# Rotating the first layer's q and k on GpSimd, and sending the maxima rows through SyncE's queue

**Trace summary.** The page is one execution under the profiler, slowest core; times in us unless marked ns, Lnnn a source line. Parts: engine busy times, 40 slices in busy tenths (PEclk is TensorE's granted clock), DMA queues, the critical chain, the costliest instruction groups (busy, mean ns, idle before and its releaser), DMA issues.

```text
span 1554.6 us, 26942 instructions
## 1 busy us (share of the span) xinstructions
PE 1466.3 (94%) x10398; PEld 816.4 (53%) x10398; DVE 1136.1 (73%) x2546; ACT 846.7 (54%) x1661; POOL 238.8 (15%) x196
## 2 busy tenths in 40 slices
PE   4599989999999999999899999999999999999997
PEld 3345445565556554565445654556455655457444
DVE  7887887776776677757787688867677678785851
ACT  2115544547575755656444465454766576565664
POOL 6211302003021302013011021100302130201000
PEclk9779999999999999999999999999999999999999
DMA  5124040040304003140400503004021300304000
GB/s 184 37 45 83 2 83 2 1 83 2 83 2 83 1 17 67 25 113 2 83 2 1 123 16 73 11 1 83 2 51 34 82 2 2 83 4 107 2 2 28
DMA packets 44094, 66.27 MB, mean 43 GB/s; under 512 B 7328, under 2 KB 18880, under 8 KB 43968
## 3 DMA queue, kind: packets, MB, share of 16 engines
q1 hardware_dynamic: 40800, 63.77, 18.2%
q10 hardware_dynamic: 3168, 0.79, 0.2%
HBM read 9.23 MB, written 4.19 MB: 9 GB/s over the span
## 4 chain that ended last, share of the span: by engine, by line
PE 81%; DVE 9%; ACT 5%; issue 2%; DMA 1%; POOL 1%; ACTq 0%; SPq 0%; POOLq 0%; DVEq 0%
PE WB L1040 24%; PE O L1187 16%; PE WB L1140 15%; PE ST L1165 14%; ACT PT L744 4%; PE ST L1168 3%; PE WB L1143 3%; DVE mxa L978 2%; PE WB L1195 2%; DVE mxb L978 1%; PE WB L1065 1%; DMA KS<-parts 1%; PE WB L1203 1%; DVE attn L1012 1%; PE WB L1106 1%
## 5 line engine op out<-in xcount | busy, mean ns | idle before, releaser
L744 ACT ACTIVATE PT<-ST 128x512 f32<-128x512 f32 (+1 forms) x1216 | 626.3, 581 | 338.4 <-PE ST L1168 258.4
L978 DVE TENSOR_REDUCE mxa<-WB 128x1 f32<-128x512 f32 (+3 forms) x864 | 526.8, 662 | 116.9 <-PE WB L1143 72.2
L1165 PE MATMUL ST<-QS,KS 99*128 99x512 bf16 (+3 forms) x1536 | 433.7, 330 | 16.8 <-ACT PT L744 11.7
L1140 PE MATMUL WB<-KS,QS 96*128 96x512 bf16 (+3 forms) x1536 | 437.0, 333 | 7.9 <-DVE attn L1012 4.6
L1187 PE MATMUL O<-PT,Vaug 128*17 128x512 f32 (+3 forms) x3072 | 287.4, 492 | 5.4 <-ACT PT L744 4.2
L978 DVE TENSOR_REDUCE mxb<-WB 128x1 f32<-128x384 f32 (+3 forms) x352 | 212.7, 633 | 49.8 <-PE WB L1143 49.2
L1165 PEld LDWEIGHTS ST<-QS,KS 99*128 99x128 bf16 x1536 | 147.5, 98 | 170.6 <-ACT PT L744 73.2
L1140 PEld LDWEIGHTS WB<-KS,QS 96*128 96x128 bf16 x1536 | 148.4, 99 | 152.2 <-DVE mxa L978 34.6
L1143 PE MATMUL WB<-negmask,identb 128*128 128x128 bf16 x1024 | 200.8, 223 | 0.0
L1168 PE MATMUL ST<-negmaskT,identb 128*128 128x128 bf16 x1024 | 198.2, 220 | 0.0
L1187 PEld LDWEIGHTS O<-PT,Vaug 128*17 128x17 f32 x3072 | 70.8, 97 | 152.3 <-issue 100.4
(11 more groups left out here) (139 smaller groups left out, 1341.7 us busy)
## 6 DMA issues: line engine op xcount, KB each, us to landing
QS<-parts SPq DMA_DIRECT2D x96, 256.0 KB, 5.0
KS<-parts SPq DMA_DIRECT2D x96, 256.0 KB, 5.0
x<-in_x SPq DMA_DIRECT2D x4, 1024.0 KB, 5.6
out<-x SPq DMA_DIRECT2D x8, 512.0 KB, 2.9
QS<-nmT ACTq DMA_DIRECT2D x32, 24.0 KB
w_q<-in_w_q SPq DMA_DIRECT2D x2, 256.0 KB, 6.1
w_k<-in_w_k SPq DMA_DIRECT2D x2, 256.0 KB, 6.0
cos<-in_cos SPq DMA_DIRECT2D x1, 512.0 KB, 5.2
```

What stands on the lines that cost most here:

```text
L744: act.activation(PT[:, q % PT_SLOTS, j:j + n, 0:wd], src, ACT.Exp, scale=float(SCALE[STAGES[k][1]])).then_inc(exp_done.sem, 1)
L978: dve.tensor_reduce(dst, bank, AX.X, ALU.max).then_inc(emptied, 1)
L1140: mm = pe.matmul(bank[:, q * wd:(q + 1) * wd], QS[0:KR, h + qb * P:h + (qb + 1) * P], KS[0:KR, h + seg * BANK:h + seg * BANK + wd], start= ...
L1165: mm = pe.matmul(ST[:, o + i * wd:o + (i + 1) * wd], KS[0:KM, h + kb * P:h + (kb + 1) * P], QS[0:KM, h + q0:h + q0 + wd], start=True, stop ...
```

**Starting point.**

- time, median of 3 runs: 1558.54 us (1558.43 to 1559.67)
- profiled execution, its own time: 1556.33 us
- its span, first to last instruction: 1554.6 us
- TensorE (PE) busy: 1466.3 us, 94%
- VectorE (DVE) busy: 1136.1 us, 73%
- ScalarE (ACT) busy: 846.7 us, 54%
- GpSimd (POOL) busy: 238.8 us, 15%
- mean granted clock of TensorE: 0.978

**Task.**

```python
def _L0_attn_ref(x, Wq, bq, Wk, bk, Wv, bv, Wo, bo):
    ...
    Q = Q * cos + _rotate_half(Q) * sin
    K = K * cos + _rotate_half(K) * sin
    scores = jnp.einsum('bhqd,bhkd->bhqk', Q, K) / scale
    scores = jnp.where(causal, scores, jnp.float32(-jnp.inf))
    ...
def _L0_ffn_ref(h, Wr, U, V, attr, Wa):    # routed low-rank experts: top 2 of 32, rank 16
    ...
def _L1_attn_ref(x, Wq, Wk, Wv, Wo):       # no rotation, no bias; scores * mask, softmax of scores / T ** 0.5
    ...
x = L0_attn_x
xn = _layernorm(x, axis=-1)
x = x + _L0_attn_ref(xn, ...) + _L0_ffn_ref(xn, ...)
xn = _layernorm(x, axis=-1)
x = x + _L1_attn_ref(xn, ...) + _L1_ffn_ref(xn, ...)
```

**Change tried.**

- Of the first layer's 32 units, 28 are rotated on GpSimd (`rotate`); VectorE keeps units 0 to 3 of stage 0. For such a unit ScalarE copies the bank three times with the bias added: two half copies into `rope_b`, halves exchanged (`halves_exchanged`), and one whole copy to the unit's slot, which empties the bank. GpSimd multiplies the first with sin and the second with cos, and subtracts.
- Units 0 to 3 of stage 0 have a slot each, in PT, which the exponentials use only later (`unit_slot`).
- SyncE issues the transfer of the maxima rows, and each stack transfer is a step of its own in the plan.
- ScalarE writes the ones rows of KS, one head at a time (`ones_below_keys`).
- The bias is added in four quarters, and the all-reduce for the weight scale of the second layer stands behind stage 1's units in the plan.

```diff
...
-STACK_NS = 15000
+STACK = [(i, kind) for i in range(len(Q_PARTS)) for kind in range(2)]
+NSTACK = len(STACK)
...
+ROTATED = [(k, c) for k, (_, l) in enumerate(STAGES) if l == 0 for c in range(NW) if k or c >= NW // 2]
...
+    if step[0] == "qk" and step[1:] in ROTATED:
+        return "act"
...
-    job("dve", ("init", 0), 2400, 60e3, [("sp", ("weights", 1))])
-    job("pool", ("wmax",), 1000, 0.0, [("dve", ("init", 0))])
+    job("dve", ("init", 0), 2400, 60e3, [("sp", ("weights", 1)), ("pool", ("third", 1, NW - 1))])
+    job("pool", ("wmax",), 13000, 60e3, [("dve", ("init", 0))])
...
+                job("act", ("swap", k, c, 0), 690, due, [("pe", ("qk", k, c))] + used)
+                job("act", ("swap", k, c, 1), 690, due, [("pe", ("qk", k, c))] + used)
+                job("act", ("qk", k, c), 690, due, [("act", ("swap", k, c, i)) for i in range(2)] + slot)
+                job("pool", ("rope", k, c), 3850, due, [done])
...
-            job("act", ("send", k, g), 100, -1.0, [("act", ("rows", k, g))] + gone, 3500.0)
+            job("sp", ("send", k, g), 700, -1.0, [("act", ("rows", k, g))] + gone, 3500.0)
...
+            return PT[:, 0, c, :] if k == 0 and c < NW // 2 else proj[:, c % 2, :]
...
+            def send_maxima(k, g):
+                sp.wait_ge(*empty(("rows", k, g)))
                 if k:
...
+                    sp.wait_ge(*st_full.upto(k - 1, (g + 1) * NEX))
+                sp.dma_start(QS[KR:KM, g * GH * T:(g + 1) * GH * T], nmT[0:3 * GH * NT, :]).then_inc(negmax_in.sem, 16)
...
-            pool.memset(KS[KR:KM, :], 1.0).then_inc(ones_ok, 1)
-            pool.wait_ge(ones_ok, 2)
...
+            def rotate(k, c):
+                kind, ot, hf = chunk(c)
+                tok = slice(hf * BANK, (hf + 1) * BANK)
+                done = ROTATED.index((k, c))
+                if done == 0:
+                    pool.wait_ge(w_in["qk"], W_IN["qk"])
+                pool.wait_ge(*empty(("qk", k, c)))
+                pool.tensor_tensor(rope_b[:, :], rope_b[:, :], sin[:, tok], ALU.mult).then_inc(products, 1)
+                pool.tensor_tensor(unit_slot(k, c), unit_slot(k, c), cos[:, tok], ALU.mult).then_inc(products, 1)
+                pool.wait_ge(products, 2 * done + 2)
+
+                pool.tensor_tensor(unit_slot(k, c), unit_slot(k, c), rope_b[:, :], ALU.subtract).then_inc(rotated, 1)
...
+                act.activation(KS[KR:KM, h * T:(h + 1) * T], cos[KR:KM, :], ACT.Exp, scale=0.0).then_inc(keys_ok, 1)
...
+                if (k, c) in ROTATED:
+                    kind, ot, _ = chunk(c)
+                    act.activation(unit_slot(k, c), bank_of(("qk", k, c)), ACT.Identity,
+                                   bias=bcol[:, kind, ot:ot + 1]).then_inc(bank_empty["act"], 1)
+                    return
...
+                act.activation(rope_b[to:to + P // 2, :], bank_of(("qk", k, c))[half, :], ACT.Identity, bias=bcol[half, kind, ot:ot + 1])
...
+                if (k, c) in ROTATED:
+                    act.wait_ge(rotated, ROTATED.index((k, c)) + 1)
+                else:
+                    act.wait_ge(*empty(("qk", k, c)))
...
+                dve.wait_ge(*biased.upto(k, (i // 2 if STAGES[k][1] == 0 else i) + 1))
...
```

More of the change, by code:

```diff
@@ L107, in plan @@
     job("dve", ("gate",), 600, 25e3, [("act", ("wz",))])
-    job("dve", ("init", 0), 2400, 60e3, [("sp", ("weights", 1))])
-    job("pool", ("wmax",), 1000, 0.0, [("dve", ("init", 0))])
+    job("dve", ("init", 0), 2400, 60e3, [("sp", ("weights", 1)), ("pool", ("third", 1, NW - 1))])
+    job("pool", ("wmax",), 13000, 60e3, [("dve", ("init", 0))])
+    for h in range(HEADS):
+        job("act", ("ones", h), 1050, 50e3 + 3e3 * h, [("act", ("second", 0, 3))] + [("act", ("ones", h - 1))] * (h > 0))
     job("dve", ("init", 1), 1200, 62e3, [("pool", ("wmax",))])
@@ L145, in plan @@
             job("act", ("xT", k, i), ac(512), at(0.05 + 0.01 * i), [("pe", ("xT", k, i))])
-        job("pool", ("bias", k), 4600, at(0.1), [("dve", ("norm", k, i)) for i in range(4)]
-            + ([("dve", ("fold",))] if l else [("sp", ("weights", 1))]))
+        for i in range(4):
+            job("pool", ("bias", k, i), 1200, at(0.3 + 0.04 * i), [("dve", ("norm", k, i))]
+                + ([("dve", ("fold",))] if l else [("sp", ("weights", 1))]))
         for c in range(NW):
@@ L160, in plan @@
             gone = [("pe", ("st", k - 1, 2 * ot + 1, NEX - 1))] if k else []
-            job("sp", ("stack", k, ot), STACK_NS, at(0.2) if ot == 0 else at(0.7),
-                [("pool", ("third", k, 4 * ot + 3))] + gone, 3000.0)
+            need = [("pool", ("third", k, 4 * ot + 3))] + gone
+            for n in range(NSTACK):
+                job("sp", ("stack", k, ot, n), 1100, at(0.2) if ot == 0 else at(0.7), need, 3500.0)
+                need = [("sp", ("stack", k, ot, n))]
         xt = [("act", ("xT", k, i)) for i in range(4)] + [("sp", ("weights", 1))]
@@ L237, in plan @@
                 free += [("pe", ("st", o // NEX // NG, o // NEX % NG, o % NEX)) for o in last_u]
-                job("pe", ("st", k, g, u), mm(n * w, 1) + 60 * n * (kb >= 4 * half), due, [("act", ("send", k, g))] + free, PE_LAG)
+                job("pe", ("st", k, g, u), mm(n * w, 1) + 60 * n * (kb >= 4 * half), due, [("sp", ("send", k, g))] + free
+                    + ([("act", ("ones", (g + 1) * GH - 1))] if k == 0 and u == 0 else []), PE_LAG)
                 v = PVS.index((half, kb))
@@ L282, in plan @@
             cost, due, after, lag = jobs[eng, step]
-            also = [a for a in jobs[emptier(step), step][2] if a != (eng, step) and a[1][0] != "split"]
+            also = jobs[emptier(step), step][2]
+            also = also + [b for a in also if a[1][0] == "swap" for b in jobs[a][2]]
+            also = [a for a in also if a != (eng, step) and a[1][0] not in ("split", "swap")]
             jobs[eng, step] = (cost, due, after + also, lag)
@@ L466, in build @@
         suffix_ok = Signal(sem("suffix_ok"), 6)
+        products, rotated = sem("products"), sem("rotated")
         negmax_parts = Signal(sem("negmax_parts"), NG)
@@ L563, in load_weights @@
                     load_weight("rest", n)
-            run = {"load": load_x, "weights": load_weights, "stack": send_stack, "store": store}
+            run = {"load": load_x, "weights": load_weights, "stack": send_stack, "send": send_maxima, "store": store}
             for s in ORDER["sp"]:
@@ L643, in later_terms @@
                                    e_all[:, g, :].unsqueeze(2).broadcast_to([P, GH * NT, VA]), ALU.mult).then_inc(ev_ready.sem, 1)
-            run = {"wmax": largest_weight, "bias": bias, "rest": first_rest, "third": third_part,
+            run = {"wmax": largest_weight, "bias": bias, "rope": rotate, "rest": first_rest, "third": third_part,
                    "suffix": suffix_sum, "ev": later_terms}
@@ L762, in attention_turned @@
                                ACT.Copy).then_inc(bank_empty["act"], 1)
-            run = {"wz": gate_exp, "sqrt": square_root, "xT": tokens_turned, "first": first_part, "second": second_part,
-                   "moe": gates, "gT": hidden_turned, "send": send_maxima, "e": later_scale, "exp": exponentials,
-                   "ocopy": outputs_copied, "aT": attention_turned, "qk": projected, "v": values, "later": later_sums,
+            run = {"wz": gate_exp, "ones": ones_below_keys, "sqrt": square_root, "xT": tokens_turned, "first": first_part, "second": second_part,
+                   "moe": gates, "gT": hidden_turned, "e": later_scale, "exp": exponentials,
+                   "ocopy": outputs_copied, "aT": attention_turned, "qk": projected, "swap": halves_exchanged, "v": values, "later": later_sums,
                    "rows": maxima_turned}
@@ L867, in projected @@
                 dve.wait_ge(*full(("qk", k, c)))
-                if c >= 2:
+                if c >= 2 and (k or c >= NW // 2 + 2):
                     dve.wait_ge(*part3.upto(k, c - 1))
```

105 lines of the change are left out of this document (59 added, 46 removed).

**Outcome.** Run time went down by 1.5%.

The changed kernel takes 1534.35 us (1533.37 to 1535.84, 4 runs), the kernel before 1558.49 beside it (1558.18 to 1559.67): 24.1 us less, a ratio of 0.9845 [0.9827, 0.9862]. Forecast were 1531 us and a range of 1511 to 1548. The profiled execution took 1535.84 us, 1.5 more than the median.

A forecast was written before the change was run, and what follows sets the result against it. The prediction took TensorE's work plus its waits as the bound, the largest wait ahead of the first scores. From 1556.3 us it took 19 for the opening and 7 for the stages, 1530.3, stated as 1531; range 1511 to 1548.

The forecast's parts named there:

- The opening, 19 us: Time before the first scores: first scores 12 us earlier plus 7 to 8 for work done early, bounded 13 to 24.
- Step (a): Opening: ones rows leave GpSimd, a 9.64 us instruction shrinks to 0.17, steps up to the rotations come 9.4 us earlier.
- step (b): Opening: own slots let four rotations follow each other; stack transfers start near 36.7 us, 33.5 earlier.
- Step (c): Opening: transfers take 12.2 us to issue, about 5 to land, at 54 us; gating hidden, else about 3 us.
- Step (d): Opening, from first maxima on: maxima and split end at 78 us, first scores at 109, 12 earlier than 121.15.
- The sum: Whole kernel: 1556.3 - 19 - 7 = 1530.3 us, stated as 1531 because the median stands 2.2 us above the profiled execution.
- The stages, 7 us: Three stages preparing a first-layer stage: rotations leaving VectorE give 2.5 us in each; upper bound 23, lower below nothing.
- rival 2: Gating in the stages: GpSimd and VectorE contend for SBUF, costing 6 us a stage or 18; 1537 to 1548 us; chance 0.13.
- ScalarE's copies, hidden: Stages: three copies of 0.6 us a unit, 14.4 us a stage, leave ScalarE 61% busy, so they cost nothing.
- rival 3: Scores: ScalarE's queue holds TensorE 3 us at each of 24 units, 72 us in all, 1609 us; chance 0.05.
- SyncE's sends, and the all-reduce behind stage 1's units, nothing: Sends: no cost unless late, then 17 us each; all-reduce: GpSimd idle there, at worst delays only stage 2's folded weights.

**Why the prediction was right, point by point.**

**The opening, 19 us.** Near in size by the medians: the run without the stages' rotations is 18.8 us faster than the kernel before. In part that is luck. In the traces (the table by stage) its opening and stage 0 together are 23.6 us shorter, not 19: the first scores come 11.5 us earlier, where I had 12, and stage 0 is 12.1 us shorter, where I had 7 to 8 for what is done early. The later stages are 8.2 us longer, which I had at nothing.

The parts are shared out otherwise than I said, too. Step (a), the ones rows, is worth 9.1 us in the trace and 5.6 in the medians, where I had 9.4. In step (b) I credited the own slots with closing up the rotations; they are worth nothing measurable. The all-reduce is worth 7 us by its hold alone, in either kernel, and more where the plan doesn't know its cost. Undone one at a time the parts come to some 12 us by the medians; the bias in quarters and TensorE's new order were not tried alone. Step (c) put the first maxima at 54 us with the gating and the values hidden. They came at 59.6: 1.1 us because the transfers started later, and 4.5 in which TensorE still had the projections behind its wait for the values, where I had named about 3. Step (d) made up for it: from the turning to the first scores I had 28 us and the trace 23.8. The eleven units begin some 1.74 us apart (88.06 and 89.78 are two of them), and I had taken 1.93, the time that one shows, which overlaps the next; the transpositions and maxima took 4.7 us, not 6 to 7. So the first scores stand at 109.62, where I said 109, because two errors of 4 to 5 us cancel.

**The sum.** The step from 1530.3 to 1531 was a slip: with the 2.2 us named there it gives 1532.5, which is nearer to the 1534.35 measured.

**The stages, 7 us.** Near in sum (5.6), again in part by luck: I had 2.5 us in each of three stages, and the trace has nearly all in stage 3 and losses of 0.4 and 1.7 in the others. Taking the rotations from VectorE altogether is worth 12.4 us by the medians, not 7. My reading took only what TensorE lacked, and in stage 3 half of the gain is busy time (204.44 to 199.70 us for the same 1397 instructions). GpSimd's products, which I had at nothing, cost 6.8 us by the medians, of which the trace puts 4.2 into these stages: that is rival 2's mechanism, priced there at 18. The Trainium skill (SBUF — State Buffer, Who interferes with whom) says that a VectorE instruction with two SBUF inputs contends with a GpSimd instruction that reads SBUF; the medians of 1208 and 426 ns agree. The prediction left out the condition that GpSimd reads SBUF, which its products do. At the split the longer steps show too, but what they cost there is open.

**ScalarE's copies, hidden.** In sum they are, and rival 3 at 24 units is refuted: TensorE's waits for exponentials come to 15.3 and 4.0 us in the whole run.

```profile
PE ST L1231 <- ACT PT L811: 15.3, 25, 1.8
...
PE O L1253 <- ACT PT L811: 4.0, 12, 0.7
```

But ScalarE's order does cost time, at units that the change doesn't touch. Before, two exponentials stood between the first and the second parts of units 4 and 5 of stage 2; in the new plan a copy and one exponential. That was in the order, and I looked only at the three places where instructions had been added. The run with the second parts later gains 14.7 us, 11.8 of them in the four groups, and some 8 of these are a loss that the new order brought: that is a term which the prediction lacks, and which the larger gain of the opening made up for. It is not the rival's wait for GpSimd, which is 0.37 us now and was 0.38 before. The list of waits for exponentials doesn't show it: 15.7 and 3.8 us remain there. What shows it is TensorE's clock in the windows.

**SyncE's sends, and the all-reduce behind stage 1's units, nothing.** For the sends no cost shows, within some 4 us. The all-reduce now runs at 255.91 us, and in the trace no other engine waits for it; no run tried what its late place costs by itself.

**What to carry to other kernels.**

When a plan sets the order, read the new order also where nothing was added: the place of a few copies in front of a row of exponentials was worth more here (11.8 us in the trace) than the whole move of the rotations (5.6). Compare a change also where nothing was meant to change: here a gain that was larger than forecast hid a loss that nobody had forecast. Look for lost time in the granted clock of windows, not only in the list of waits, and put the true cost of a rare long step into the plan, since one that was 12 us too low cost some 15 us by the medians beside the hold itself. Work moved to an idle engine is not free where both engines read the same memory: measure it by shrinking the work and leaving every wait in place.

**What the hardware showed that was not expected.**

An all-reduce over one column shows 0.38 us of busy time and holds GpSimd for 13.25 (5.79 + 0.38 + 7.08). A stretch in which TensorE was short of work for 1.6 of 4 us was followed by 4 us at a granted clock of 0.70, in which four products of a projection took 2.94 us, against 1.88 in the opening at 88 us. VectorE's instruction of 0.42 us with two SBUF inputs takes 1.2 us beside a GpSimd product.
